# Cross-attention stack on one core: folds of the masked weights per head, 64 rows at a time

## The chip, the cores and the metric

One core of a Trainium2 chip. The metric is the device time of one execution in microseconds (us); of the kernel before there are three executions, with a median of 1576.38 us.

## The reference

Four cross-attention layers run one after the other over x (4 batches, 1024 tokens, 512 features) with one context (4 batches, 64 keys, 1024 features). Layers 0 and 2 ("grouped") have an RMS norm, 16 query heads of 32 and 4 key heads; layers 1 and 3 ("masked") have 16 heads of 64 and a bias on some keys. What matters here is the masked layer:

```python
q = hidden_states @ Wq                     # 512 -> 16 heads of 64
k = encoder_hidden_states @ Wk             # 1024 -> 16 heads of 64
v = encoder_hidden_states @ Wv
logits = einsum('bhqd,bhkd->bhqk', q, k) * 64 ** -0.5 + col_bias
out = einsum('bhqk,bhkd->bhqd', softmax(logits), v)
out = out.transpose(0, 2, 1, 3).reshape(B, HW, 1024) @ Wo + bo + hidden_states
```

The context is short (64 keys), so the kernel multiplies the weights into it once: per head, Wq k gives a matrix of 512 x 64 that turns x straight into logits, and v Wo one of 64 x 512 that turns probabilities straight into the output. These products are the folds.

## The kernel before, in words

Every product is taken in three matmuls: each operand is split into a high part (rounded for the fast matmul type) and a low part (the rest), and high x high, high x low and low x high are summed in a PSUM bank. ScalarE (ACT) writes the high parts, VectorE (DVE) or GpSimd (POOL) subtracts for the low ones.

The program has a first stage and then eight iterations (two pairs of layers, four batches). The first stage and the beginning of the first iteration work through 32 folds, numbered n: 0 to 7 and 16 to 23 are Q folds (Wq times k), 8 to 15 and 24 to 31 are O folds (v times Wo). One step of it, for a pair of heads:

- `m_made(n)` (TensorE, 24 matmuls of 256 columns) makes k or v of two heads for all four batches in a bank, 128 rows of features by 256 columns (batch, key).
- `kv_hi(n)` on ScalarE and `kv_lo(n)` on VectorE copy that bank out, in two halves of 64 rows each. They write to the tile `bd`, a block diagonal: head 0 stands in rows 0 to 63 and head 1 in rows 64 to 127, in different columns, and the rest is zero from a memset at the start. A block diagonal of 128 rows by 512 columns lets one matmul serve both heads of four batches.
- `folding(n)` (TensorE, L364 to L366) fills four banks with three matmuls each, 12 of 128 rows and 512 columns: `OB[2]`, `OB[3]`, `TB`, `MX` (called FB 0 to 3). Half of what it multiplies is zero.
- `taken_out(n)`: ScalarE copies FB 0 and 1 (L693), VectorE FB 2 and 3 (L957), to a staging tile, which has two places (even and odd n).
- `f_store(n)` on the queue of SyncE (SP) sends the four pieces of 256 KB to DRAM (L218 and L220), `s_fm` for Q folds and `s_fn` for O folds. A staging place is free when the store of n - 2 has landed: `taken_out` waits for that.

TensorE runs them shifted: `m_made(n)`, then `folding(n - 1)`. The first 24 folds are done ahead of the first block of tokens ("the first stage" below); folds 24 to 31 are done during it, each step with the logits of one group of tokens: `scores`, `m_made`, `folding` ("the second stage").

```python
for n in range(EARLY):            # first stage
    m_made(n)
    if n > 0:
        folding(n - 1)
for u in range(STEPS):            # second stage
    scores(it, 0, u, True)
    m_made(EARLY + u)
    if u > 0:
        folding(EARLY + u - 1)
```

SyncE's queue is in order and holds all loads of weights and all stores of folds: per n `w_load` (512 KB), `f_store(n - 9)`, `f_load(n - 3)` (256 KB), with the loads of other tiles between. All share the 16 DMA engines of the core. After the folds the eight iterations load the folded weights back through `ring`, 256 KB at a time (L305 for `s_fn`).

Of the kernel before, what the change touches and what calls it, by code (L numbers as in the profile page):

```python
# [7 lines left out]
F32 = mybir.dt.float32  # L8
# [34 lines left out]
def bass_cross_attention_stack(nc, xT, ctxT, wkvM, wkvG, wqG, woG, wqM, woM, normw, bo, masks, idx, xs):  # L43
# [12 lines left out]
    with ctx:  # L56
# [8 lines left out]
        sFN = nc.dram_tensor("s_fn", (PAIRS, BATCH, KC, P, D), F32, kind="Internal").ap()  # L65
# [72 lines left out]
        bd = [foldM[:, :, i, 0:HALF] for i in range(2)]  # L138
# [26 lines left out]
        def staged(n, o):  # L165

            if n % 2 == 0:
                return ring[:, o, :] if n < 8 else X[0][:, o, :]
            if n < EARLY:
                return prob[0][:, 2 + o // 2, (o % 2) * BLK:(o % 2 + 1) * BLK]  # L170
            return wraw[:, o, :]

        def pair(n, part, r):

            rows = slice(64 * r, 64 * r + 64)
            return bd[n % 2][rows, part, :].rearrange("p (b h k) -> p b h k", b=BATCH, h=2)[:, :, r, :]
# [17 lines left out]
        def _(sp):  # L194
# [58 lines left out]
            for n in range(4, MASKED + 9):  # L253
# [17 lines left out]
                if n == 19:  # L271
                    sp.wait_ge(S["zero"], 3)
# [5 lines left out]
                if n == 20:  # L278
                    sp.wait_ge(f_st[0], 4 * 64)
# [7 lines left out]
            sp.wait_ge(f_st[1], 16 * 64)  # L287
            sp.wait_ge(S["ws_lo"], DC)
            sp.dma_start(wraw[:, :, :], woG[0]).then_inc(S["ld_w"], 16)
            sp.wait_ge(f_st[0], 16 * 64)  # L290
            sp.dma_start(X[0][:, :, :], xT[0, 0]).then_inc(S["ld_x0"], 16)

            def body(it, lp, first, last):
# [54 lines left out]
                for t in range(KC):  # L348
                    ring_load(t % 4, sFN[lp, b, t], ("fb_lo", 12 * it + t + 1))
# [10 lines left out]
        def _(pe):  # L360
# [1025 lines left out]
```

## Time and profile before

| what | value |
|---|---|
| median of three executions | 1576.38 us (1576.0 to 1577.24) |
| the profiled execution | 1576.36 us, its span 1574.6 us |
| TensorE busy | 1560.3 us (99%) |
| VectorE, ScalarE, GpSimd busy | 71%, 49%, 56% |
| granted TensorE clock | 1.0 of full speed |

A busy TensorE is one with a matmul in the array; the ends of matmuls are modelled, so pace is read from start to start. The share of the DMA engines is the sum of the times of all packets over 16 engines' time; it can pass 1.0 a little.

### The profile page before, as it was taken

To read this page: it belongs to the slowest core of one execution; us is meant where nothing else is said; L and a number is where in the kernel's file an instruction comes from. 1 tells how busy PE (TensorE), PEld (TensorE's weight loads), DVE (VectorE), ACT (ScalarE), POOL (GpSimd) and SP (SyncE) were. 2 spreads that over 40 slices of the span, in tenths; PEclk is the share of its full clock that TensorE was granted. 3 is DMA by queue.
4 is the path that set the end of the run, shared out by engine and by line. 5 is a ranking of instruction groups with operands and counts; after the bars stand their busy time and mean duration, and the time that the engine had idled before them with its cause. 6 is when DMAs were issued, how large, how long until landed. Compare 5 with 4: busy or idle time off the path is not lost.

```text
span 1574.6 us, 22823 instructions
## 1 busy us (share of the span) xinstructions
PE 1560.3 (99%) x8160; PEld 1325.8 (84%) x8160; DVE 1117.4 (71%) x1825; ACT 771.3 (49%) x1353; POOL 886.7 (56%) x809
## 2 busy tenths in 40 slices
PE   8999999999999999999999999999999999999998
PEld 7998888888888888888888888888888888888887
DVE  6777659765786658765886578666876588657864
ACT  4566556435643465435643564346533564256431
POOL 0523347646864676467664676467646765467531
PEclk9999999999999999999999999999999999999999
DMA  9899562222321331122312232133113232222101
GB/s 346 309 327 374 204 227 93 61 74 94 114 61 34 127 105 51 40 85 77 111 57 74 94 114 61 34 128 109 49 37 94 74 108 55 73 94 87 54 1 54
DMA packets 118431, 171.92 MB, mean 109 GB/s; under 512 B 35760, under 2 KB 69040, under 8 KB 112176
## 3 DMA queue, kind: packets, MB, share of 16 engines
q1 hardware_dynamic: 115424, 153.16, 30.1%
q10 hardware_dynamic: 2736, 16.78, 2.6%
q8 instruction: 66, 1.08, 0.3%
q0 software_dynamic: 160, 0.53, 0.1%
q14 instruction: 45, 0.37, 0.1%
HBM read 118.53 MB, written 51.91 MB: 108 GB/s over the span
## 4 chain that ended last, share of the span: by engine, by line
PE 96%; DMA 2%; DVE 0%; SPq 0%; ACT 0%; issue 0%; ACTq 0%
PE OB L364 17%; PE OB L366 17%; PE OB L365 17%; PE SB L364 10%; PE SB L366 9%; PE SB L365 9%; PE TB L481 5%; PE MX L364 2%; PE MX L366 2%; PE MX L365 2%; PE MX L481 2%; PE SB L464 1%; PE OB L379 1%; DMA s_fn<-x 1%; PE OB L382 0%; DMA s_fm<-prob 0%
## 5 line engine op out<-in xcount | busy, mean ns | idle before, releaser
L1244 POOL TENSOR_TENSOR prob<-prob,small 128x512 f32<-128x512 f32 x256 | 277.8, 1087 | 283.6 <-DVE small L1036 283.5
L1238 POOL TENSOR_TENSOR prob<-prob,small 128x512 f32<-128x512 f32 x128 | 136.3, 1065 | 153.1 <-DVE small L1011 153.1
L778 ACT ACTIVATE pT<-TB 128x512 fp32r<-128x512 f32 x192 | 113.9, 593 | 217.1 <-PE TB L481 216.9
L364 PE MATMUL OB<-pT,foldN 128*128 128x512 f32 x512 | 205.0, 400 | 0.0
L364 PE MATMUL SB<-foldM,xhl 128*128 128x512 f32 x512 | 200.4, 391 | 0.8 <-issue 0.6
L365 PE MATMUL OB<-pT,foldN 128*128 128x512 f32 x512 | 199.8, 390 | 0.0
L366 PE MATMUL OB<-pT,foldN 128*128 128x512 f32 x512 | 199.8, 390 | 0.0
L366 PE MATMUL SB<-foldM,xhl 128*128 128x512 f32 x512 | 199.7, 390 | 0.0
L365 PE MATMUL SB<-foldM,xhl 128*128 128x512 f32 x512 | 199.3, 389 | 0.0
L1017 DVE SCALAR_TENSOR_TENSOR prob<-SB,aux 128x512 f32<-128x512 f32 x128 | 87.4, 682 | 152.8 <-PE SB L366 152.8
L918 DVE TENSOR_TENSOR pT<-TB,pT 128x512 fp32r<-128x512 f32 x192 | 128.9, 671 | 88.1 <-ACT pT L778 87.3
L762 ACT ACTIVATE prob<-prob 128x512 f32<-128x512 f32 x128 | 80.6, 630 | 182.2 <-DVE prob L1023 181.1
L1011 DVE TENSOR_REDUCE small<-prob 128x8 f32<-128x512 f32 x128 | 87.4, 682 | 89.4 <-ACT prob L771 88.0
L771 ACT ACTIVATE prob<-SB 128x512 f32<-128x512 f32 x128 | 76.5, 598 | 118.0 <-PE SB L366 115.2
L1023 DVE TENSOR_TENSOR prob<-prob,small 128x512 f32<-128x512 f32 x128 | 123.6, 966 | 4.5
L1252 POOL TENSOR_TENSOR xqhl<-ring,xqhl 128x512 fp32r<-128x512 f32 x64 | 82.6, 1300 | 72.0 <-ACT xqhl L700 72.0
L364 PEld LDWEIGHTS SB<-foldM,xhl 128*128 128x128 f32 x512 | 96.1, 188 | 24.9 <-POOL xhl L1273 3.6
L481 PE MATMUL TB<-ident,prob 128*128 128x128 f32 x768 | 115.0, 272 | 1.0 <-DVE pT L918 1.0
L366 PEld LDWEIGHTS OB<-pT,foldN 128*128 128x128 f32 x512 | 96.1, 188 | 21.0
L366 PEld LDWEIGHTS SB<-foldM,xhl 128*128 128x128 f32 x512 | 96.1, 188 | 20.2
L365 PEld LDWEIGHTS SB<-foldM,xhl 128*128 128x128 f32 x512 | 96.1, 188 | 19.6
L481 PEld LDWEIGHTS TB<-ident,prob 128*128 128x128 f32 x768 | 94.1, 140 | 21.5 <-issue 1.4
(159 smaller groups left out, 4112.7 us busy)
## 6 DMA issues: line engine op xcount, KB each, us to landing
prob<-in_wkvM_dram SPq DMA_DIRECT2D x32, 512.0 KB, 6.9
ring<-s_fm SPq DMA_DIRECT2D x64, 256.0 KB, 4.9
ring<-s_fn SPq DMA_DIRECT2D x64, 256.0 KB, 2.6
out_dram<-x ACTq DMA_DIRECT2D x15, 1024.0 KB, 3.9
s_fm<-prob SPq DMA_DIRECT2D x32, 256.0 KB, 5.1
wraw<-in_wqG_dram SPq DMA_DIRECT2D x8, 1024.0 KB, 8.7
s_fn<-x SPq DMA_DIRECT2D x32, 256.0 KB, 5.1
ring<-in_xT_dram SPq DMA_DIRECT2D x32, 256.0 KB, 3.4
```

The costliest lines, as they stand in the source:

```text
L364: pe.matmul(out, a_hi, b_hi, start=start, stop=False)
L365: pe.matmul(out, a_hi, b_lo, start=False, stop=False)
L366: return pe.matmul(out, a_lo, b_hi, start=False, stop=stop)
L481: last = pe.transpose(out[:, tt * P:(tt + 1) * P], pr[:, tt, t * P:(t + 1) * P], ident[:, :])
L778: act.activation(pT[:, t % 2, 0, :], t_bank(ph, t)[:, :], ACT.Copy).then_inc(S["pt_hi"], 1)
L918: return dve.tensor_tensor(out, psum, hi.bitcast(F32), ALU.subtract)
L1011: dve.reduce_max(hmax[u % 2], own, AX_X).then_inc(S["maxed"], 1)
L1017: dve.scalar_tensor_tensor(out=own, in0=bank, scalar=M_SCALE, in1=row, op0=ALU.mult, op1=ALU.add).then_inc(S["biased"], 1)
L1023: dve.tensor_tensor(own, own, hmax[u % 2].unsqueeze(2).broadcast_to([P, HH, KEYS]), ALU.subtract).then_inc(S["evac"], 1)
L1238: pool.tensor_tensor(own, own, hmax[u % 2].unsqueeze(2).broadcast_to([P, HH, KEYS]), ALU.subtract).then_inc(S["evac"], 1)
L1244: pool.tensor_tensor(own, own, rsum[u % 2].unsqueeze(2).broadcast_to([P, HH, KEYS]), ALU.mult).then_inc(S["normed"], 1)
L1252: pool.tensor_tensor(xqhl[:, 1, c % 2, :], ring[:, c, :], xqhl[:, 0, c % 2, :].bitcast(F32), ALU.subtract).then_inc(S["x_lo"], 1)
```

## The change

- The block diagonal goes, with its four memsets and one count of the semaphore `zero`. `kv_hi` and `kv_lo` copy the bank as it is, one instruction of 128 x 256 each in place of two of 64 x 256.
- A fold now takes each head by itself: the operands are rows 0 to 63 for one head and rows 64 to 127 for the other, and matmuls of the two row groups alternate, each into a bank of its own (FB 0 and 1, then FB 2 and 3). A Q fold is 24 matmuls of 64 rows and 256 columns, an O fold 12 of 64 rows and 512 columns.
- A pair of banks is signalled once; ScalarE then copies the first of them and VectorE the second, at the same time. For Q folds these copies put the two heads' columns side by side in runs of 64.
- A fold is stored in two pieces of 512 KB in place of four of 256 KB, in a new layout of `s_fn`; its load back takes two DMAs of 64 rows in place of one of 128.

```diff
@@ -62,7 +62,7 @@
 
 
         sFM = nc.dram_tensor("s_fm", (PAIRS, KC, DC, P, BATCH, P), F32, kind="Internal").ap()
-        sFN = nc.dram_tensor("s_fn", (PAIRS, BATCH, KC, P, D), F32, kind="Internal").ap()
+        sFN = nc.dram_tensor("s_fn", (PAIRS, KC, BATCH // 2, 2, P, D), F32, kind="Internal").ap()
         sKG = nc.dram_tensor("s_kg", (PAIRS, BATCH, 2, P, KEYS), F32, kind="Internal").ap()
         sVG = nc.dram_tensor("s_vg", (PAIRS, BATCH, KEYS, 2, P), F32, kind="Internal").ap()
         sAux = nc.dram_tensor("s_aux", (PAIRS, P, AUX), F32, kind="Internal").ap()
@@ -135,7 +135,7 @@
         whl = [flatN[:, i * 2048:(i + 1) * 2048].rearrange("p (s c m) -> p s c m", s=2, c=CC) for i in range(4)]
         f32 = [X[1][:, i, :] for i in range(4)]
         fhl = [pT[:, i, :, :] for i in range(2)]
-        bd = [foldM[:, :, i, 0:HALF] for i in range(2)]
+        kv = [foldM[:, :, i, 0:BATCH * KEYS] for i in range(2)]
         stK = [xqhl[:, lp, 0, :].rearrange("p (s n) -> p s n", s=2) for lp in range(PAIRS)]
         stV = [xqhl[:, lp, 1, :].rearrange("p (h s n) -> p h s n", h=2, s=2) for lp in range(PAIRS)]
         kG4 = kG[:, :, :].rearrange("p s (j n) -> p s j n", j=KVH)
@@ -162,18 +162,20 @@
                 return bank[:, 0:BATCH * KEYS], stK[lp][:, 0], stK[lp][:, 1]
             return bank[:, 0:P], stV[lp][:, i - 1, 0], stV[lp][:, i - 1, 1]
 
-        def staged(n, o):
+        def staged(n):
 
             if n % 2 == 0:
-                return ring[:, o, :] if n < 8 else X[0][:, o, :]
+                return ring if n < 8 else X[0]
             if n < EARLY:
-                return prob[0][:, 2 + o // 2, (o % 2) * BLK:(o % 2 + 1) * BLK]
-            return wraw[:, o, :]
-
-        def pair(n, part, r):
-
-            rows = slice(64 * r, 64 * r + 64)
-            return bd[n % 2][rows, part, :].rearrange("p (b h k) -> p b h k", b=BATCH, h=2)[:, :, r, :]
+                return prob[0][:, 2:4, :].rearrange("p a (o n) -> p (a o) n", n=BLK)
+            return wraw
+
+        def own(n, i, r):
+
+            if n // KC % 2 == 0:
+                flat = staged(n)[:, 2 * i:2 * i + 2, :].rearrange("p o (b h k) -> p (o b) h k", b=BATCH, h=2)
+                return flat[:, :, r, :], FB[2 * i + r][:, :].rearrange("p (ob k) -> p ob k", k=KEYS)
+            return staged(n)[:, 2 * i + r, :], FB[2 * i + r][:, :]
 
         def t_bank(ph, t):
 
@@ -209,15 +211,14 @@
 
             def f_store(n):
                 lp, t = n // (2 * KC), n % KC
-                for o in range(4):
-                    if o < 2:
-                        sp.wait_ge(S["ev_a"], 2 * n + o + 1)
+                for i in range(2):
+                    sp.wait_ge(S["ev_a"], 2 * n + i + 1)
+                    sp.wait_ge(S["ev_d"], 2 * n + i + 1)
+                    if n // KC % 2 == 0:
+                        dst = sFM[lp, t, 2 * i:2 * i + 2].rearrange("o p b n -> p o (b n)")
                     else:
-                        sp.wait_ge(S["ev_d"], 2 * n + o - 1)
-                    if n // KC % 2 == 0:
-                        sp.dma_start(sFM[lp, t, o].rearrange("p b n -> p (b n)"), staged(n, o)).then_inc(f_st[n % 2], 16)
-                    else:
-                        sp.dma_start(sFN[lp, o, t], staged(n, o)).then_inc(f_st[n % 2], 16)
+                        dst = sFN[lp, t, i].rearrange("r p d -> p r d")
+                    sp.dma_start(dst, staged(n)[:, 2 * i:2 * i + 2, :]).then_inc(f_st[n % 2], 16)
 
             def g_store(lp, i):
                 sp.wait_ge(S["taken"], g_step(lp, i) + 1)
...
@@ -346,7 +347,10 @@
                     sp.wait_ge(S["ws_lo"], 8 * it + 8)
                     sp.dma_start(wraw[:, :, :], wqG[nxt]).then_inc(S["ld_w"], 16)
                 for t in range(KC):
-                    ring_load(t % 4, sFN[lp, b, t], ("fb_lo", 12 * it + t + 1))
+                    sp.wait_ge(S["fb_lo"], 12 * it + t + 1)
+                    for r in range(2):
+                        sp.dma_start(ring[64 * r:64 * r + 64, t % 4, :],
+                                     sFN[lp, t, b // 2, r, 64 * (b % 2):64 * (b % 2) + 64, :]).then_inc(ld_ring[t % 4], 16)
 
             for it in range(ITS):
                 body(it, it // BATCH, it == 0, it == ITS - 1)
@@ -397,21 +401,25 @@
                 last.then_inc(S["made"], 1)
 
             def folding(n):
-                if n == 0:
-                    pe.wait_ge(S["zero"], 3)
                 pe.wait_ge(S["taken"], m_step(n) + 1)
                 pe.wait_ge(S["f_lo"], n + 1)
-                w, kv = fhl[n % 2], bd[n % 2]
-                for o in range(4):
-                    cut = slice(o * P, (o + 1) * P)
-                    if n > 0 and o < 2:
-                        pe.wait_ge(S["ev_a"], 2 * n + o - 1)
-                    elif n > 0:
-                        pe.wait_ge(S["ev_d"], 2 * n + o - 3)
-                    if n // KC % 2 == 0:
-                        last = three(FB[o][:, :], w[:, 0, cut], w[:, 1, cut], kv[:, 0, :], kv[:, 1, :], True, True)
-                    else:
-                        last = three(FB[o][:, :], kv[:, 0, cut], kv[:, 1, cut], w[:, 0, :], w[:, 1, :], True, True)
+                w, x = fhl[n % 2], kv[n % 2]
+                parts = ((0, 0), (0, 1), (1, 0))
+                for i in range(2):
+                    if n > 0:
+                        pe.wait_ge(S["ev_a"], 2 * n + i - 1)
+                        pe.wait_ge(S["ev_d"], 2 * n + i - 1)
+                    for a in range(2 if n // KC % 2 == 0 else 1):
+                        for m, (p, q) in enumerate(parts):
+                            for r in range(2):
+                                rows = slice(64 * r, 64 * r + 64)
+                                if n // KC % 2 == 0:
+                                    cut = slice((2 * i + a) * P, (2 * i + a + 1) * P)
+                                    last = pe.matmul(FB[2 * i + r][:, 256 * a:256 * a + 256], w[rows, p, cut], x[rows, q, :],
+                                                     start=(m == 0), stop=(m == 2))
+                                else:
+                                    last = pe.matmul(FB[2 * i + r][:, :], x[rows, p, i * P:(i + 1) * P], w[rows, q, :],
+                                                     start=(m == 0), stop=(m == 2))
                     last.then_inc(S["folded"], 1)
 
             for i in range(GROUP):
...
@@ -669,32 +681,28 @@
             def f_hi(n):
                 act.wait_ge(f_in[n % 4], 16 * (n // 4 + 1))
                 if n >= 2:
-                    act.wait_ge(S["folded"], 4 * (n - 1))
+                    act.wait_ge(S["folded"], 2 * (n - 1))
                 act.activation(fhl[n % 2][:, 0, :], f32[n % 4], ACT.Copy).then_inc(S["f_hi"], 1)
 
             def kv_hi(n):
                 act.wait_ge(S["made"], m_step(n) + 1)
-                if n == 0:
-                    act.wait_ge(S["zero"], 3)
                 if n >= 2:
-                    act.wait_ge(S["folded"], 4 * (n - 1))
-                for r in range(2):
-                    src = OB[m_step(n) % 2][64 * r:64 * r + 64, 0:BATCH * KEYS].rearrange("p (b k) -> p b k", b=BATCH)
-                    last = act.activation(pair(n, 0, r), src, ACT.Copy)
-                last.then_inc(S["kv_hi"], 1)
+                    act.wait_ge(S["folded"], 2 * (n - 1))
+                act.activation(kv[n % 2][:, 0, :], OB[m_step(n) % 2][:, 0:BATCH * KEYS], ACT.Copy).then_inc(S["kv_hi"], 1)
 
             def taken_out(n):
-                for o in range(2):
-                    act.wait_ge(S["folded"], 4 * n + o + 1)
-                    if n >= 2 and o == 0:
-                        act.wait_ge(f_st[n % 2], 64 * (n // 2))
-                    if n == EARLY + 1 and o == 0:
+                for i in range(2):
+                    act.wait_ge(S["folded"], 2 * n + i + 1)
+                    if n >= 2 and i == 0:
+                        act.wait_ge(f_st[n % 2], 32 * (n // 2))
+                    if n == EARLY + 1 and i == 0:
                         act.wait_ge(S["ws_lo"], DC)
-                    act.activation(staged(n, o), FB[o][:, :], ACT.Copy).then_inc(S["ev_a"], 1)
+                    to, out = own(n, i, 0)
+                    act.activation(to, out, ACT.Copy).then_inc(S["ev_a"], 1)
 
             def x_hi(it, ph, c, first):
                 a = 2 * it + ph
-                act.wait_ge(ld_ring[c], 16 * (6 * it + (ph + 1 if first else 2 * ph + 1)))
+                act.wait_ge(ld_ring[c], 16 * (8 * it + (ph + 1 if first else 2 * ph + 1)))
                 if not (first and ph == 0 and c < 2):
                     act.wait_ge(S["qchunk"], 4 * a + c - 1)
                 act.activation(xqhl[:, 0, c % 2, :], ring[:, c, :], ACT.Copy).then_inc(S["x_hi"], 1)
...
@@ -942,19 +949,17 @@
 
             def kv_lo(n):
                 dve.wait_ge(S["kv_hi"], n + 1)
-                for r in range(2):
-                    src = OB[m_step(n) % 2][64 * r:64 * r + 64, 0:BATCH * KEYS].rearrange("p (b k) -> p b k", b=BATCH)
-                    last = lo_part(pair(n, 1, r), src, pair(n, 0, r))
-                last.then_inc(S["taken"], 1)
+                lo_part(kv[n % 2][:, 1, :], OB[m_step(n) % 2][:, 0:BATCH * KEYS], kv[n % 2][:, 0, :]).then_inc(S["taken"], 1)
 
             def taken_out(n):
-                for o in range(2, 4):
-                    dve.wait_ge(S["folded"], 4 * n + o + 1)
-                    if n >= 2 and o == 2:
-                        dve.wait_ge(f_st[n % 2], 64 * (n // 2))
-                    if n == EARLY + 1 and o == 2:
+                for i in range(2):
+                    dve.wait_ge(S["folded"], 2 * n + i + 1)
+                    if n >= 2 and i == 0:
+                        dve.wait_ge(f_st[n % 2], 32 * (n // 2))
+                    if n == EARLY + 1 and i == 0:
                         dve.wait_ge(S["ws_lo"], DC)
-                    dve.tensor_copy(staged(n, o), FB[o][:, :]).then_inc(S["ev_d"], 1)
+                    to, out = own(n, i, 1)
+                    dve.tensor_copy(to, out).then_inc(S["ev_d"], 1)
 
             for h in range(2):
                 dve.wait_ge(S["cx_hi"], h + 1)
```

How the instructions stand: SyncE and TensorE of both kernels, with names as in the program. On TensorE, the first Q fold (fold 0) of the kernel before, between two `m_made` (rows `OB0<-xhl,foldN`; a name's right side is moving tile, stationary tile):

```order
49 L364 MATMUL OB0<-xhl,foldN 128x256
50 L365 MATMUL OB0<-xhl,foldN 128x256
51 L366 MATMUL OB0<-xhl,foldN 128x256
52 L364 MATMUL OB2<-foldM,pT 128x512
53 L365 MATMUL OB2<-foldM,pT 128x512
54 L366 MATMUL OB2<-foldM,pT 128x512
55 L364 MATMUL OB3<-foldM,pT 128x512
56 L365 MATMUL OB3<-foldM,pT 128x512
57 L366 MATMUL OB3<-foldM,pT 128x512
```

Three matmuls per bank, bank after bank; `TB` and `MX` follow in the same way. The same place after the change:

```order
50 L369 MATMUL OB0<-xhl,foldN 128x256
51 L370 MATMUL OB0<-xhl,foldN 128x256
52 L418 MATMUL OB2<-foldM,pT 128x256
53 L418 MATMUL OB3<-foldM,pT 128x256
54 L418 MATMUL OB2<-foldM,pT 128x256
55 L418 MATMUL OB3<-foldM,pT 128x256
56 L418 MATMUL OB2<-foldM,pT 128x256
57 L418 MATMUL OB3<-foldM,pT 128x256
58 L418 MATMUL OB2<-foldM,pT 128x256
```

Twelve matmuls now alternate between `OB2` and `OB3`, then twelve between `TB` and `MX`. An O fold after the change, on TensorE (fold 8; before it had the rows of the first excerpt with `pT,foldM`):

```order
439 L421 MATMUL OB2<-pT,foldM 128x512
440 L421 MATMUL OB3<-pT,foldM 128x512
441 L421 MATMUL OB2<-pT,foldM 128x512
442 L421 MATMUL OB3<-pT,foldM 128x512
443 L421 MATMUL OB2<-pT,foldM 128x512
444 L421 MATMUL OB3<-pT,foldM 128x512
```

Six matmuls of full width fill each pair of banks, twelve a fold as before. SyncE's queue in the first stage, before:

```order
50 L202 DMA prob1<-in_wkvM_dram 128x1024
51 L220 DMA s_fn<-x0 128x512 x4
52 L208 DMA x1<-in_woM_dram 128x512
53 L202 DMA prob1<-in_wkvM_dram 128x1024
54 L220 DMA s_fn<-prob0 128x512 x4
```

And after the change:

```order
50 L204 DMA prob1<-in_wkvM_dram 128x1024
51 L221 DMA s_fn<-x0 128x2x512 x2
52 L210 DMA x1<-in_woM_dram 128x512
53 L204 DMA prob1<-in_wkvM_dram 128x1024
54 L221 DMA s_fn<-prob0 128x2x512 x2
```

The order of loads and stores is the same; a fold's store is two instructions.

## Rows read from the trace of the kernel before

**Rows 1.** The page's head and parts 1 and 2.
```profile
span 1574.6 us, 22823 instructions
...
PE 1560.3 (99%) x8160; PEld 1325.8 (84%) x8160; DVE 1117.4 (71%) x1825; ACT 771.3 (49%) x1353; POOL 886.7 (56%) x809
...
PEclk9999999999999999999999999999999999999999
```
**Rows 2.** The page's part 4, the chain that ended last.
```profile
PE 96%; DMA 2%; DVE 0%; SPq 0%; ACT 0%; issue 0%; ACTq 0%
```
**Rows 3.** Timeline of TensorE: start, us, engine, line, output, moving and stationary tile.
```profile
102.24 0.40 PE L364 MATMUL OB<-pT,foldM 128*128 128x512 f32 x1
...
104.98 0.28 PE L364 MATMUL OB<-xhl,foldN 128*128 128x256 f32 x1
...
107.86 0.40 PE L364 MATMUL OB<-pT,foldM 128*128 128x512 f32 x1
...
192.42 0.40 PE L364 MATMUL OB<-pT,foldM 128*128 128x512 f32 x1
...
195.16 0.28 PE L364 MATMUL SB<-kG,foldM 128*128 128x256 f32 x1
...
195.88 0.28 PE L364 MATMUL OB<-xhl,foldN 128*128 128x256 f32 x1
...
198.76 0.40 PE L364 MATMUL OB<-pT,foldM 128*128 128x512 f32 x1
```
**Rows 4.** Windows: stretch, length, engines' busy us, clock, DMA share, GB/s.
```profile
20.00:36.00 16.00, 16.00 (x104) 14.57 (x103) 12.16 (x20) 9.54 (x17) 0.00 (x0) 1.00 1.03 400
36.00:48.00 12.00, 12.00 (x79) 11.05 (x78) 4.50 (x8) 4.39 (x9) 0.00 (x0) 1.00 0.61 207
48.00:74.00 26.00, 26.00 (x176) 24.04 (x176) 19.73 (x29) 15.72 (x29) 19.61 (x30) 1.00 0.99 340
74.00:119.00 45.00, 45.00 (x291) 41.07 (x289) 34.89 (x47) 28.36 (x51) 11.74 (x18) 1.00 0.99 332
119.00:160.00 41.00, 40.22 (x245) 35.67 (x244) 29.76 (x45) 26.49 (x49) 11.31 (x16) 1.00 1.02 373
...
180.00:226.00 46.00, 46.00 (x289) 41.62 (x288) 35.32 (x63) 30.63 (x56) 18.49 (x17) 1.00 0.63 223
```
**Rows 5.** Timeline of ScalarE and TensorE, what ended their idle time before.
```profile
118.47 1.09 ACT L693 ACTIVATE prob<-OB 128x512 f32<-128x512 f32 x2 [2.94 <-DMA s_fn<-prob]
...
160.56 1.08 ACT L693 ACTIVATE prob<-OB 128x512 f32<-128x512 f32 x2 [2.79 <-DMA s_fm<-prob]
...
125.85 0.47 PE L364 MATMUL OB<-foldM,pT 128*128 128x512 f32 x1 [0.78 <-ACT x L693]
```
**Rows 6.** Timeline of TensorE, eight matmuls of one column.
```profile
705.01 0.95 PE L464 MATMUL SB<-small,sqsum 128*128 128x1 f32 x8
```
**Rows 7.** Windows of two steps of the second stage.
```profile
193.42:199.76 6.34, 6.34 (x44) 5.85 (x43) 5.35 (x10) 4.61 (x9) 2.23 (x3) 1.00 0.50 182
199.76:206.10 6.34, 6.34 (x44) 5.85 (x43) 4.34 (x9) 3.79 (x8) 2.66 (x3) 1.00 0.45 168
```
**Rows 8.** Groups of instructions up to 180 us, by form; copies out of a bank.
```profile
L683 ACT ACTIVATE foldM<-OB 64x256 fp32r<-64x256 f32 x51 | 19.3, 378 | 28.6 <-PE OB L366 28.3
...
L723 ACT ACTIVATE xqhl<-OB 128x256 fp32r<-128x256 f32 x2 | 0.8, 384 | 5.9 <-PE OB L379 5.9
```
**Rows 9.** Timeline around the end of the second stage, ScalarE and TensorE.
```profile
231.20 0.63 ACT L717 ACTIVATE wqo<-wraw 128x512 fp32r<-128x512 f32 x1 [3.34 <-DMA wraw<-in_woG_dram]
...
234.23 0.63 PE L481 MATMUL TB<-ident,prob 128*128 128x128 f32 x4 [1.02 <-DVE pT L918]
```
**Rows 10.** Timeline of SyncE's queue, issues: a store of a fold, loads back.
```profile
100.89 2.53 SPq L220 DMA_DIRECT2D s_fn<-x  x4
...
444.90 23.88 SPq L305 DMA_DIRECT2D ring<-s_fn  x8
```
**Rows 11.** Waits after 240 us: who waited for whom, us in total, times, longest.
```profile
ACT foldN L786 <- DMA ring<-s_fn: 35.2, 8, 4.5
```

More of the change, by code:

```diff
@@ L271, in _ @@
                 if n == 19:
-                    sp.wait_ge(S["zero"], 3)
+                    sp.wait_ge(S["zero"], 2)
                     for i in range(PAIRS):
@@ L278, in _ @@
                 if n == 20:
-                    sp.wait_ge(f_st[0], 4 * 64)
+                    sp.wait_ge(f_st[0], 4 * 32)
                 if 20 <= n < 20 + DC:
@@ L286, in _ @@
                         sp.dma_start(ring[:, c, :], xT[0, 1, :, c, :]).then_inc(ld_ring[c], 16)
-            sp.wait_ge(f_st[1], 16 * 64)
+            sp.wait_ge(f_st[1], 16 * 32)
             sp.wait_ge(S["ws_lo"], DC)
             sp.dma_start(wraw[:, :, :], woG[0]).then_inc(S["ld_w"], 16)
-            sp.wait_ge(f_st[0], 16 * 64)
+            sp.wait_ge(f_st[0], 16 * 32)
             sp.dma_start(X[0][:, :, :], xT[0, 0]).then_inc(S["ld_x0"], 16)
@@ L447, in q_bound @@
                             elif j == 2:
-                                pe.wait_ge(S["ev_a"], 2 * MASKED if ph else 2 * EARLY)
+                                pe.wait_ge(S["ev_a"], (2 * MASKED if ph else 2 * EARLY) - 1)
+                            elif j == 3:
+                                pe.wait_ge(S["ev_d"], (2 * MASKED if ph else 2 * EARLY) - 1)
                         elif c == 0:
@@ L471, in transposes @@
                 if first and ph == 1 and t == 0:
-                    pe.wait_ge(S["ev_d"], 2 * MASKED)
+                    pe.wait_ge(S["ev_a"], 2 * MASKED)
                 elif ph == 3 and t == 1:
@@ L511, in product @@
                     pe.wait_ge(S["ld_vg"], 64 * (it + 1))
-                if t == 0 and ph == 1 and not first:
+                if t == 0 and ph == 1 and first:
+                    pe.wait_ge(S["ev_d"], 2 * MASKED)
+                elif t == 0 and ph == 1:
                     pe.wait_ge(S["pt_lo"], 8 * (k - 1))
-                elif t % 2 == 0 and not (t == 0 and first and ph == 1):
+                elif t % 2 == 0:
                     pe.wait_ge(S["ot_lo"], 4 * a + t // 2)
@@ L784, in part_hi @@
             def part_hi(it, i, first):
-                act.wait_ge(ld_ring[i % 4], 16 * (6 * it + (2 if i < 4 and not first else 3 + i // 4)))
+                if i < 4:
+                    act.wait_ge(ld_ring[i % 4], 16 * (8 * it + (3 if first else 2)))
+                else:
+                    act.wait_ge(ld_ring[i % 4], 16 * (8 * it + 2 * (1 + i // 4)))
                 act.activation(fold_part(i, 0), ring[:, i % 4, :], ACT.Copy).then_inc(S["fold_hi"], 1)
@@ L819, in body @@
                     if first and u == 0:
-                        act.wait_ge(f_st[1], 64 * EARLY // 2)
+                        act.wait_ge(f_st[1], 32 * EARLY // 2)
                     copied(it, 0, u)
@@ L922, in _ @@
             dve.memset(small[:, 12:16], -0.5).then_inc(S["idented"], 1)
-            for i in range(2):
-                for part in range(2):
-                    last = dve.memset(bd[i][:, part, :].bitcast(F32), 0.0)
-            last.then_inc(S["zero"], 1)
             dve.memset(kG[:, :, :].bitcast(F32), 0.0).then_inc(S["zero"], 1)
```

## The prediction

> **What bounds the kernel now.** I read the page's head and its slices first: TensorE is busy for 99% of the span, at a granted clock of 1.00 (its 2.4 GHz level) in every slice [rows 1]. The chain that ended last says the same, TensorE 96% and DMA 2% [rows 2]. So a change pays where it takes time off TensorE, and only as far as nothing else is late at that place. The change touches matmuls in two stretches alone: the first stage, from about 20 to 160 us with 24 folds, and the second, from 172 to 223 us with 8. From there on TensorE's work is the same.
>
> Next I read TensorE's pace from start to start. A fold starts at 102.24, the next `m_made` at 104.98, the next fold at 107.86 [rows 3]: 2.74 us for 12 matmuls of 512 columns (0.228 each), 2.88 us for 24 of 256 columns (0.120 each), 5.62 us a step. In the second stage a fold from 192.42 to 195.16 and 0.72 us of logits come together with 2.88 us of `m_made`: 6.34 us from 192.42 to 198.76 [rows 3]. All 32 folds cost 32 x 2.74 = 87.7 us of TensorE.
>
> Last I read the windows of those stretches for what else is full. The 16 DMA engines are: their share is 1.03, 0.61, 0.99, 0.99 and 1.02 in the five stretches from 20 to 160 us [rows 4]. Stores are already late there: ScalarE waits 2.94 us for one at 118.47 and 2.79 us at 160.56, and at 125.85 this reaches TensorE, which stands 0.78 us because a bank had not been copied out [rows 5]. In the second stage the share is 0.63 [rows 4] and TensorE has no idle time. So the first stage is bound by TensorE and, hardly less, by DMA; the second by TensorE alone. This split decides the sum.
>
> **The folds on TensorE.** No row shows a matmul of 64 rows, so I bound it. Upper end: the two row groups take turns. Then a Q fold is 24 x 0.120 = 2.88 us and an O fold 12 x 0.228 = 2.74 us: nothing gained. Lower end: they run side by side and weight loads hide. Then a Q fold is 12 x 0.120 = 1.44 us and an O fold 6 x 0.228 = 1.37 us. Between them stands the loading of weights, one per matmul. The nearest row is eight matmuls of a single column with 128 x 128 weights: 0.95 us in all [rows 6], of which some 0.25 us is the last one's own time, so (0.95 - 0.25) / 7 = 0.10 us from start to start, and next to nothing of it is multiplying. If loads follow one another at that pace, a Q fold is 24 x 0.10 = 2.4 us (loads bind), an O fold max(1.37, 12 x 0.10 = 1.2) = 1.37 us (multiplying binds). I take these two: side by side, with loads in turn, since the row measures loads alone.
>
> The Trainium skill, "TensorE: Matmul & The Clock Gate", section "LDWEIGHTS (loading the stationary operand)", says that a load's time goes by its columns, not its rows, so half the rows do not make it shorter; at its 128 / 1.2 = 107 ns a Q fold would be an estimated 2.6 us. The trace's 0.10 us agrees, though at full height.
>
> Each fold is also entered and left once. The first matmul of a fold after a stop shows 0.47 us, one without a stop 0.40 [rows 3, 5]; I charge 0.08 us for each turn, 0.16 per fold. So a Q fold becomes 2.56 us (0.18 less) and an O fold 1.53 (1.21 less).
>
> **First stage.** TensorE alone would give 16 x 0.18 + 8 x 1.21 = 12.6 us. But the bytes do not change, and stores keep their 2 KB runs. The engines worked 16 x 1.03 + 12 x 0.61 + 26 x 0.99 + 45 x 0.99 + 41 x 1.02 = 135.9 us in these 140 us [rows 4]. At the best share held for long, 1.03, that takes 131.9 us: room for 8.1 us. Of it 12 x (1.03 - 0.61) = 5.0 us is the hole from 36 to 48 us, where loads wait for TensorE's first steps; it closes only by what the three folds before it save, 0.5 us. That leaves 3.1 + 0.5 = 3.6 us for the stage; the other 9 us of TensorE's gain turn into waits for stores, seen as folds waiting for banks. Bounds: 0 (the late stores eat it all) and 8.1 us.
>
> **Second stage.** 8 x 1.21 = 9.7 us, if nothing is late next. A step becomes 6.34 - 1.21 = 5.13 us. VectorE is busy 5.35 us in a step with a weight split and 4.34 in one without [rows 7]. It loses one of its two copies of 64 x 256: on ScalarE such a copy is 378 ns and one of 128 x 256 is 384 [rows 8], so half the instructions are half the time, about 0.4 us on either engine. 5.35 - 0.4 = 4.95 us fits under 5.13, barely; ScalarE's 4.61 fits well. Stores there need 0.63 x 46 = 29 us of the engines in some 37 us. Bounds: 8 x (6.34 - 5.35) = 7.9 us if VectorE stops the steps, 8 x 1.37 = 11 us with free turns.
>
> **The rest.** The memsets at the start go while TensorE waits for its first load: nothing. Copies out of a bank are four per fold as before, now two at a time; their runs of 64 I price like the rows before. A store's issue takes SyncE 2.53 us for four instructions [rows 10], about half for two, which helps its queue and is in no sum. At the end of the second stage ScalarE waits 3.34 us for the next weights, which are asked for once the last store has landed, and TensorE loses 1.02 us [rows 9]; a last piece of 512 KB lands later than one of 256, I charge 0.5 us. In the iterations each load of `s_fn` is two instructions: eight loads spread over 23.88 us on SyncE [rows 10] become sixteen, and each may land about 0.6 us (a quarter of 2.53) later. ScalarE waits for them 35.2 us in 8 places [rows 11] while TensorE goes on, so the cover is there; without it the price would be 8 x 0.6 = 5 us.
>
> **Sum.** 3.6 + 9.7 - 0.5 = 12.8 us off the profiled execution's 1576.36, which is the median but for 0.02 us: 1563.6, say 1564 us.
>
> **Rivals.**
>
> *The row groups take turns.* Nothing overlaps, and each fold pays its turns: Q folds 2.88 + 0.16 = 3.04 (0.30 more), O folds 2.90 (0.16 more). 16 x 0.30 + 8 x 0.16 + 8 x 0.16 = 7.4 us: 1584 us. For it: no row shows two matmuls in the array side by side. Against: both operands and both banks differ between neighbours. It decides from the point where a pair of O matmuls starts more than 0.44 us after the pair before (0.228 each, less the turns).
>
> *The turn between full and half height is dear.* If the array must run empty at each, a turn costs what a matmul lasts beyond its pace: 0.40 - 0.228 = 0.17 us [rows 3], 0.34 per fold. Q folds then give 2.74 - 2.74 = 0, O folds 1.03. Second stage 8.2 us, first stage 2 us (the eight O folds lie where the share is 0.99: 45 x 0.04 = 1.8): 1576.4 - 10.2 + 0.5 = 1567 us. The Trainium skill, "TensorEngine Tiling (Array Packing)", section "Key Properties", says that a change of tiling mode drains TensorE. No row here shows a change of mode; it is why this case has a chance of its own.
>
> *Loads overlap too.* Q folds 1.44 + 0.16 = 1.60, 1.14 less. With DMA as the ceiling the first stage gives its 8.1 us and the second 9.7: 1559 us. If the engines' share were no ceiling, 16 x 1.14 + 8 x 1.21 = 27.9 us there: 1539 us. Against the last: stores were late at shares of 1.02.
>
> **How the numbers follow.** Forecast 0.55 (1564, its own range 1559 to 1569), dear turns 0.17 (1567), loads overlap 0.12 (1559, a third of that 1539), turns taken 0.16 (1584). About 0.2%, some 3 us, is what a measurement of this kernel can tell from no change. Faster by more: the first three cases less a little for those that come out small, 0.81; within: 0.05; slower: most of the last, 0.14. The range for 8 in 10 reaches from 1547, part of the way to the case without a ceiling, to 1577, where most of the last case is left out.
>
> **What would show it.** In the trace after: two fold matmuls on different banks that start within some 0.1 us of each other; O folds near 1.5 us and Q folds near 2.5 us from first start to the next `m_made`; steps of the second stage near 5.1 us; longer waits of ScalarE and VectorE for `s_fm` and `s_fn` in the first stage, TensorE idle before folds there, DMA share 1.03 or more from 74 to the stage's end; TensorE unchanged after the second stage. Wrong if O folds last 2.7 us, if Q folds fall to 1.6, or if the first stage is shorter by far more than 8 us.

## The result, and the profile after

The changed kernel takes 1570.77 us (1568.8 to 1571.71), the kernel before in the same runs 1576.78 us; the ratio is 0.996 (95% interval 0.9948 to 0.9972). Forecast were 1564 us: faster, as said, but by 6.0 us where the sum had 12.8.

The head of the page after, and the chain that ended last:

```profile
span 1568.8 us, 23264 instructions
...
PE 1538.6 (98%) x8352; PEld 1304.0 (83%) x8352; DVE 1101.2 (70%) x1789; ACT 754.4 (48%) x1321; POOL 886.3 (56%) x809
...
PEclk9998999999999999999999999999999999999999
...
PE 91%; DMA 5%; DVE 1%; issue 1%; ACT 1%; POOL 0%; SPq 0%; ACTq 0%; DVEq 0%; POOLq 0%
```

Against [rows 1, 2]: TensorE lost 21.7 us of busy time, yet the span lost 5.8. DMA's part of the chain grew from 2% to 5%, and in one slice of the page, from 118 to 157 us, the granted clock is under 0.9 (digit 8 in the row `PEclk`). Most of the time saved was given back as waiting, and four starts on TensorE say where. In the timeline of the kernel before, the first `m_made`, the first q matmul of block 0 (end of the first stage), the first q matmul of block 1 (end of the second) and the norm matmuls after it:

```profile
16.32 0.36 PE L364 MATMUL OB<-xhl,foldN 128*128 128x256 f32 x1
...
159.76 0.40 PE L364 MATMUL OB<-xqhl,wqo 128*128 128x512 f32 x1
...
223.24 0.39 PE L364 MATMUL OB<-xqhl,wqo 128*128 128x512 f32 x1
...
238.13 0.94 PE L464 MATMUL SB<-small,sqsum 128*128 128x1 f32 x8
```

The same four after the change:

```profile
17.01 0.36 PE L368 MATMUL OB<-xhl,foldN 128*128 128x256 f32 x1
...
154.61 0.79 PE L368 MATMUL OB<-xqhl,wqo 128*128 128x512 f32 x1
...
210.54 0.49 PE L368 MATMUL OB<-xqhl,wqo 128*128 128x512 f32 x1
...
232.21 0.95 PE L474 MATMUL SB<-small,sqsum 128*128 128x1 f32 x8
```

| stretch | before | after | difference |
|---|---|---|---|
| to the first `m_made` | 16.32 | 17.01 | +0.7 |
| first stage | 143.44 | 137.60 | -5.8 |
| second stage, with block 0's q | 63.48 | 55.93 | -7.6 |
| q of block 1, "the tail" | 14.89 | 21.67 | +6.8 |
| all the rest | 1336.47 | 1336.59 | +0.1 |

At 210.54 us the kernel is 12.7 us ahead, almost what was forecast in all. The tail then gives 6.8 of it back. (The 0.7 us at the start is scatter of this execution: in the other traces of the changed program the first `m_made` starts between 15.9 and 16.3 us.)

**The folds.** TensorE's timeline of a Q fold after the change (before: 12 matmuls of 0.228 each, [rows 3]):

```profile
27.62 0.98 PE L418 MATMUL OB<-foldM,pT 64*128 64x256 f32 x12
28.43 0.28 PE L418 MATMUL TB<-foldM,pT 64*128 64x256 f32 x1
28.44 0.28 PE L418 MATMUL MX<-foldM,pT 64*128 64x256 f32 x1
28.55 0.28 PE L418 MATMUL TB<-foldM,pT 64*128 64x256 f32 x1
28.55 0.28 PE L418 MATMUL MX<-foldM,pT 64*128 64x256 f32 x1
...
29.24 0.39 PE L368 MATMUL OB<-xhl,foldN 128*128 128x256 f32 x1
...
32.30 0.98 PE L418 MATMUL OB<-foldM,pT 64*128 64x256 f32 x12
```

Two matmuls on two banks start within 0.01 us, a pair every 0.12 (the two `OB` banks stand merged in one row). The fold takes 1.62 us (27.62 to 29.24), the next `m_made` 3.06 (to 32.30) where it took 2.88. O folds take 1.57 us: 174.93 to 176.50 below, and a step of the second stage 5.35 us.

```profile
174.93 0.97 PE L421 MATMUL OB<-pT,foldM 64*128 64x512 f32 x6
...
176.50 0.39 PE L368 MATMUL SB<-kG,foldM 128*128 128x256 f32 x1
...
180.28 0.96 PE L421 MATMUL OB<-pT,foldM 64*128 64x512 f32 x6
```

**The tail.** SyncE's issues at that place in the kernel before:

```profile
219.39 2.37 SPq L220 DMA_DIRECT2D s_fn<-x  x4
222.03 2.46 SPq L220 DMA_DIRECT2D s_fn<-wraw  x4
226.26 0.33 SPq L289 DMA_DIRECT2D wraw<-in_woG_dram  x1
```

After the change, SyncE's issues, then ScalarE's and TensorE's timeline, then windows of the tail (columns as in [rows 4]):

```profile
208.85 1.05 SPq L221 DMA_DIRECT2D s_fn<-x  x2
211.06 0.95 SPq L221 DMA_DIRECT2D s_fn<-wraw  x2
217.59 0.35 SPq L290 DMA_DIRECT2D wraw<-in_woG_dram  x1
...
222.50 0.63 ACT L725 ACTIVATE wqo<-wraw 128x512 fp32r<-128x512 f32 x1 [7.20 <-DMA wraw<-in_woG_dram]
...
225.53 1.09 PE L491 MATMUL TB<-ident,prob 128*128 128x128 f32 x4 [4.89 <-DVE pT L929]
...
210.54:220.60 10.06, 10.06 (x49) 8.03 (x47) 2.27 (x5) 2.62 (x6) 3.80 (x4) 1.00 0.67 236
220.60:225.53 4.93, 0.04 (x2) 0.03 (x1) 0.69 (x1) 2.67 (x5) 1.80 (x2) 0.91 0.99 382
225.53:232.21 6.68, 6.68 (x19) 5.42 (x20) 2.77 (x4) 3.40 (x6) 4.45 (x4) 0.55 0.93 296
```

The last two folds have no `m_made` between them and now take little more than half the time, so their stores, 2 MB, are issued later against TensorE's work: the first 1.7 us before the end of the second stage (210.54 - 208.85), where it had been 3.9 us (223.24 - 219.39). The next weights (woG) are asked for only when the last of these stores has landed, since fold 31 is staged in their place: 7.05 us after the stage's end (217.59 - 210.54), where it had been 3.02 (226.26 - 223.24). ScalarE's queue stands 7.20 us at them, where it stood 3.34 [rows 9]. Behind it in that queue is the copy `pT` that TensorE needs. TensorE stands 4.89 us, and then has a granted clock of 0.55, near its 1.2 GHz level. The price in parts: 4.93 - 1.02 = 3.9 us of standing, and 6.68 us for work that took 238.13 - 234.23 = 3.90 us at full clock [rows 9], 2.8 us more.

The 4.03 us by which woG comes later have two parts. Windows from the end of the second stage to the end of the stores, before (one row) and after (two):

```profile
223.24:225.80 2.56, 2.56 (x13) 2.12 (x12) 1.78 (x4) 0.00 (x0) 0.00 (x0) 1.00 0.98 373
```

```profile
210.54:215.35 4.81, 4.81 (x25) 3.99 (x24) 1.59 (x5) 2.62 (x6) 1.23 (x2) 1.00 1.00 370
215.35:217.10 1.75, 1.75 (x12) 1.44 (x11) 0.68 (x1) 0.00 (x0) 1.75 (x3) 1.00 0.07 20
```

With all 16 DMA engines at work the stores outlast the second stage by 4.81 us in place of 2.56, so 2.25 us come from the later start of the stores. Then, for 1.75 us, the share is 0.07, about one engine of 16, which still works off its packets while the others are done. In this trace a load of 16 KB of the program's own code (queue `instruction` on the page) starts among the stores, at 214.54 us, and takes 0.92 us; in the kernel before it falls at 217.0 us, where no store runs. In the traces of e2, e3, e4 and e10 such a load also falls among these stores and one engine also ends last; in e9, with the old folds, neither is so. That the code load is what makes the engine late is likely, but no run tests it.

**The first stage.** Late stores were forecast there, and the rows show them. SyncE's issues of the `vG` loads, ScalarE's longest wait for a store, and the fold behind it:

```profile
95.47 7.33 SPq L242 DMA_DIRECT2D vG<-s_vg  x4
...
112.78 0.60 ACT L701 ACTIVATE prob<-OB 128x512 f32<-128x512 f32 x1 [5.34 <-DMA s_fn<-prob]
...
113.63 1.65 PE L418 MATMUL OB<-foldM,pT 64*128 64x256 f32 x12 [3.97 <-DVE prob L962]
...
20.00:154.61 134.61, 121.31 (x1082) 111.03 (x1080) 88.39 (x124) 72.60 (x130) 41.71 (x61) 0.96 1.00 358
```

The fold waits for a copy by VectorE, which waits for the same store. TensorE stands 13.3 of 134.6 us in the stage, and the share of the DMA engines is 1.00. After the 3.97 us the clock is low here too, 0.50: that fold lasts 2.86 us (to 116.49), not 1.62.

### The profile page after: what moved, and what is told of

It reads as the page before. It is cut to its first block, busy times and chain, and to the rows that moved or that the text cites. A ratio compares the mean times of both kernels' runs of the same rounds, so it can differ in the third digit from the quotient of the medians.

```text
span 1568.8 us, 23264 instructions
## 1 busy us (share of the span) xinstructions
PE 1538.6 (98%) x8352; PEld 1304.0 (83%) x8352; DVE 1101.2 (70%) x1789; ACT 754.4 (48%) x1321; POOL 886.3 (56%) x809
## 4 chain that ended last, share of the span: by engine, by line
PE 91%; DMA 5%; DVE 1%; issue 1%; ACT 1%; POOL 0%; SPq 0%; ACTq 0%; DVEq 0%; POOLq 0%
PE OB L368 16%; PE OB L370 15%; PE OB L369 15%; PE SB L368 10%; PE SB L370 9%; PE SB L369 9%; PE TB L491 5%; PE MX L368 2%; PE MX L370 2%; PE MX L369 2%; PE MX L491 2%; DMA s_fn<-x 2%; DMA s_fn<-prob 1%; DMA s_fm<-prob 1%; PE SB L474 1%
```

## The experiments

### Is the tail made by the late weights? (e1, e2, e4)

e1 stages folds 29 and 31 in another tile, so that woG can be loaded early:

```diff
+            if n >= EARLY + 4:
+                h = 2 * (n // 2 % 2)
+                return prob[1][:, h:h + 2, :].rearrange("p a (o n) -> p (a o) n", n=BLK)
             return wraw
...
                 if n >= 9:
                     f_store(n - 9)
+                if n == 38:
+                    sp.wait_ge(f_st[1], 14 * 32)
+                    sp.wait_ge(S["ws_lo"], DC)
+                    sp.dma_start(wraw[:, :, :], woG[0]).then_inc(S["ld_w"], 16)
...
             sp.wait_ge(f_st[1], 16 * 32)
-            sp.wait_ge(S["ws_lo"], DC)
-            sp.dma_start(wraw[:, :, :], woG[0]).then_inc(S["ld_w"], 16)
...
```

(and ScalarE waits twice more, before it writes to the new place and before that is used again.)

> The last two O folds of odd number (29 and 31) are staged in prob[1] instead of wraw, so the output weights of the first grouped layer (woG) are loaded into wraw after the store of fold 29 is issued and no longer after the last store has landed. Theory 1 (after the second stage TensorE stands because ScalarE's queue stands at woG, whose load waits for the last store): the 7.20 us wait of ScalarE and the 4.89 us idle of TensorE go, the granted clock stays at 1.00, and from the first q matmul of block 1 to the norm matmuls it takes 13.9 us (14.89 of the kernel before less its 1.02 of idle) instead of 21.7: 7.8 us off, 1563 us. Theory 2 (what is late there is the DMA engines themselves, full with the last stores and the next block's loads): TensorE stands at another load, and the time stays within 2 us of 1570.8.

Measured: 1560.81 us, ratio 0.9901 (0.9886 to 0.9916). The window of the tail, in its trace:

```profile
208.46:222.28 13.82, 13.82 (x69) 11.42 (x68) 5.25 (x10) 8.46 (x17) 10.15 (x9) 1.00 0.76 268
```

13.82 us without idle time, at full clock: theory 1, with the number that it gave for the tail. (The time is 2 us under the expected; in this profile the tail starts 2.1 us earlier, at 208.46. In e2's, whose program is the change's up to there, it starts 1.4 us earlier, at 209.13, so most of this may be scatter.)

e2 leaves the late load and only takes it out of the way of others in ScalarE's queue:

```diff
                 pt_hi(it, 1, 0)
-                ws_hi(it, DC)
+                if not first:
+                    ws_hi(it, DC)
                 x_hi(it, 1, 3, first)
                 pt_hi(it, 1, 1)
-                ws_hi(it, DC + 1)
+                if not first:
+                    ws_hi(it, DC + 1)
                 pt_hi(it, 1, 2)
                 ot_hi(2 * it, 0)
+                if first:
+                    ws_hi(it, DC)
+                    ws_hi(it, DC + 1)
                 ws_hi(it, DC + 2)
```

(`first` is the first iteration.)

> Only ScalarE's order at the start of block 1 in the first iteration is changed: the two high parts of woG that it takes first come after the copies that TensorE waits for. woG still lands some 12 us after the second stage's end. Theory 1 in its narrow form (the weights are not needed yet, they only block the queue): woG lands at 222.5 in that trace, the q matmuls end near 224.4, so nothing is missed: 1563 us, the same as with early weights. Theory 1 in its wide form (the products that need the weights then wait for them): TensorE stands later, at the first products with wqo, for 2 to 4 us: 1566 to 1568 us.

Measured: 1561.49 us, 0.9902 (0.9887 to 0.9917), the same as e1, and the same tail of 13.82 us (209.13 to 222.95) though woG is issued as late as before, 7.00 us after the second stage. So the weights were not needed yet: the narrow form. What cost the tail 21.67 - 13.82 = 7.85 us was an in-order queue standing at something that others had to pass. The rest of the 9.3 us by which the time fell is in the earlier start, which no run explains.

e4 goes back to four pieces per fold:

```diff
...
-                    sp.dma_start(dst, staged(n)[:, 2 * i:2 * i + 2, :]).then_inc(f_st[n % 2], 16)
+                    for r in range(2):
+                        o = 2 * i + r
...
+                        sp.dma_start(dst, staged(n)[:, o, :]).then_inc(f_st[n % 2], 16)
```

(`dst` is the place of one piece; the counts of the stores follow.)

> The changed kernel with its folds stored in four pieces of 256 KB as in the kernel before, each pair issued when both of its banks are copied. If the larger pieces make the last store land late: woG is asked for 2 to 4 us sooner after the second stage and the time is 1566 to 1569 us. If the last two folds are only closer together (the same bytes in less time): no more than 1 us, 1570 to 1572 us, or slower by what the doubled issues cost SyncE in the first stage.

Measured: 1569.42 us, 0.9952 (0.9937 to 0.9967). In its trace woG is issued at 217.10 us, 6.70 after the second stage's end at 210.40; with two pieces it was 7.05 (7.00 to 7.08 in the traces of e2, e3 and e10). The size of the piece, which the forecast had charged with 0.5 us, is worth 0.35 there; the time lies between the two ranges expected and is not told apart from the change.

### Where does the folds' gain come from? (e3, e8)

e3 puts the two heads one after the other in the program:

```diff
-                    for a in range(2 if n // KC % 2 == 0 else 1):
-                        for m, (p, q) in enumerate(parts):
-                            for r in range(2):
+                    for r in range(2):
+                        for a in range(2 if n // KC % 2 == 0 else 1):
+                            for m, (p, q) in enumerate(parts):
```

> The same matmuls, but within each pair of banks all of the first head's rows first, then all of the second's. If the gain is that neighbours in different row groups and banks run side by side: a fold goes back to 2.74 to 2.9 us of multiplying plus some 0.36 us for its turns, 0.3 to 0.5 us a step more than the kernel before in 32 steps, and the end of the second stage is like that of the kernel before: 1584 to 1592 us. If the gain came from elsewhere (copies of 128 x 256, half the store issues): about 1571 us as before this edit.

Measured: 1569.56 us, 0.9953 (0.9937 to 0.997): the time of the second case, but not for its reason. Copies and issues are not the cause, as e8 below shows; the order did not do what I thought. An O fold in its trace:

```profile
80.91 0.97 PE L421 MATMUL OB<-pT,foldM 64*128 64x512 f32 x6
81.71 0.39 PE L421 MATMUL TB<-pT,foldM 64*128 64x512 f32 x1
81.72 0.39 PE L421 MATMUL MX<-pT,foldM 64*128 64x512 f32 x1
81.94 0.39 PE L421 MATMUL TB<-pT,foldM 64*128 64x512 f32 x1
81.95 0.39 PE L421 MATMUL MX<-pT,foldM 64*128 64x512 f32 x1
...
82.50 0.38 PE L368 MATMUL OB<-xhl,foldN 128*128 128x256 f32 x1
```

In the program three matmuls on `TB` stand ahead of the three on `MX`; on the chip the first on `MX` starts 0.01 us after the first on `TB`, before the second. The O fold lasts 1.59 us, as in the change (1.57). A Q fold, with six matmuls a head in a row, lasts 1.97 in place of 1.62: there the overlap is partly lost.

e8, on e1's version, lets both heads read the same 64 rows, so that one row group does all and the second head's folds are left out:

```diff
-                                rows = slice(64 * r, 64 * r + 64)
+                                rows = slice(0, 64)
```

> On top of the version with folds 29 and 31 staged in prob[1]: both heads' matmuls read rows 0 to 63, so they share one row group; banks, counts, copies and stores stay as they are, and the second head's folds are left out (the first head's stand in their place). If the gain is two row groups at work side by side: a Q fold takes 24 x 0.12 + 0.18 = 3.06 us and an O fold 12 x 0.228 + 0.2 = 2.94 us, some 1.4 us a step more than with two groups in the second stage, and the whole is 1578 to 1590 us. If neighbours overlap for another reason (two banks, half the rows): folds stay at 1.6 us, 1561 us.

Measured: 1588.18 us, 1.0076 (1.0061 to 1.0091), 27 us over e1. A Q and an O fold, each with the next matmul of another kind, in its trace:

```profile
27.99 1.69 PE L423 MATMUL OB<-foldM,pT 64*128 64x256 f32 x12
...
29.64 0.28 PE L423 MATMUL MX<-foldM,pT 64*128 64x256 f32 x1
29.76 0.28 PE L423 MATMUL TB<-foldM,pT 64*128 64x256 f32 x1
...
31.04 0.38 PE L373 MATMUL OB<-xhl,foldN 128*128 128x256 f32 x1
...
79.27 1.65 PE L426 MATMUL OB<-pT,foldM 64*128 64x512 f32 x6
...
82.21 0.39 PE L373 MATMUL OB<-xhl,foldN 128*128 128x256 f32 x1
```

In the Q fold one start every 0.12 us where it was a pair; 3.05 and 2.94 us a fold, as worked out. So it is two row groups at work that halves a fold. Half the rows alone make a fold longer than the 2.74 us of the block diagonal.

### What holds the first stage? (e5, e6, e7, e11)

All on e1's version, 1560.81 us. e5 makes the runs of a store 4 KB:

```diff
-        sFN = nc.dram_tensor("s_fn", (PAIRS, KC, BATCH // 2, 2, P, D), F32, kind="Internal").ap()
+        sFN = nc.dram_tensor("s_fn", (PAIRS, KC, BATCH // 2, P, 2, D), F32, kind="Internal").ap()
```

(and `s_fm` likewise, with their loads.)

> On top of the version with folds 29 and 31 staged in prob[1] (1560.8 us): the layouts of s_fm and s_fn are turned so that a store's runs are 4 KB instead of 2 KB, same bytes and same pieces; in the trace a packet of 2 KB takes 84 ns of an engine and one of 4 KB 159 ns. If the first stage is bound by the DMA engines: a fold's store costs 512 x 84 / 16 = 2.69 us before and 256 x 159 / 16 = 2.54 us now, 24 x 0.15 = 3.5 us less, 1557 us. If the stage is held by single late moments (small packets, issue) or by TensorE: within 1.5 us of 1560.8.

Measured: 1560.80 us, 0.9897 (0.9883 to 0.9912): no difference. So some 3.5 us less of the engines' time for stores, by the times of their packets, bought nothing: that this time binds, as I had it, is not borne out.

e6 moves the loads of `kG` and `vG`:

```diff
-                if n == 19:
+                if n == 31:
...
-                if n == 21:
+                if n == 33:
```

> On top of the version with folds 29 and 31 staged in prob[1] (1560.8 us): the loads of kG and vG, whose runs are short and whose four issues of vG hold SyncE's queue for over 7 us, are moved from the middle of the first stage to its end and behind it. In that trace TensorE stands 9 us before the folds from 98 to 127 us (longest 4.12), the moment of these loads. If they are the cause (queue held and engines taken): 3 to 6 us less, about 1556.5 us. If the stores' bytes are the limit, the waits come back later in the stage: at most 1.5 us less.

Measured: 1554.07 us, 0.9858 (0.9842 to 0.9875), 6.7 us less. Windows of the same stretch, e1 above and e6 below:

```profile
92.00:128.00 36.00, 26.76 (x231) 24.05 (x229) 19.05 (x28) 17.11 (x32) 16.66 (x26) 0.95 1.00 351
```

```profile
92.00:128.00 36.00, 33.58 (x310) 30.39 (x311) 26.13 (x36) 21.57 (x40) 18.16 (x26) 1.00 1.04 401
```

TensorE is busy 6.8 us more, at full clock, and the engines move 401 GB/s in place of 351 at nearly the same share. Where the bytes are lost shows in the change's own trace, in a window for the 7.33 us in which SyncE issues the `vG` loads and one for what follows:

```profile
95.47:102.80 7.33, 6.65 (x55) 6.04 (x54) 4.86 (x6) 3.49 (x7) 1.59 (x2) 1.00 1.04 369
102.80:108.00 5.20, 3.93 (x32) 3.32 (x31) 2.94 (x5) 3.35 (x6) 1.71 (x2) 1.00 0.73 122
```

While the queue is held, the engines still have earlier work and move 369 GB/s; after that, with little issued behind and the short packets under way, they move 122 GB/s at a share of 0.73.

e7 has both edits, e5's and e6's.

> Both edits on the version with folds 29 and 31 staged in prob[1]. If both act on the same limit (the DMA engines' time in the first stage), their gains add until TensorE's own pace binds, 24 x 4.68 us a step: about 1553 us. If each only moves the wait, about 1558 us or more.

Measured: 1553.76 us, 0.9852 (0.9838 to 0.9867), e6's time: the wider runs add nothing there either.

e11 asks what it is in those loads: it leaves them in the stage, but on GpSimd's queue (`vG` likewise).

```diff
-                    kg_load(0)
...
-                    vg_load(0)
...
+            for r in range(4):
+                pool.dma_start(kG4[32 * r:32 * r + 32, :, :, KEYS * r:KEYS * (r + 1)].bitcast(F32),
...
```

> On top of the version with folds 29 and 31 staged in prob[1] (1560.8 us): the first loads of kG and vG stay in the middle of the first stage, with the same runs and bytes, but GpSimd's queue issues them, so SyncE's queue is not held. Moving them to the end of the stage gave 1554.07 us. If what hurts is SyncE's queue (7.33 us for four issues, with the stores behind them): 1554 to 1556 us here too. If what hurts is the time that their short packets take of the engines: 1559 to 1562 us, as with early loads on SyncE. Half of each: about 1557.5.

Measured: 1555.52 us, 0.9867 (0.9851 to 0.9884), most of e6's gain, as expected if SyncE's queue is what hurts: four issues that hold it for 7.33 us, with every store behind them. But the run does not settle it, since two more things changed. The packets are not the same: e1's trace has 3460 of under 512 bytes in the stretch of these loads (84 to 108 us), e11's has 245 (120 to 131 us). And GpSimd came to these loads at 120.05 us, where SyncE had come to them at 84.71 and 93.86. Shown is that these loads at that place on SyncE's queue cost 5 to 7 us; how much of it is the held queue and how much the short packets stays open.

### Would the kernel before have gained as much? (e9, e10)

e9 gives the kernel before the edits of e2 and e6, e10 gives them to the changed kernel.

> The kernel before, with the two remedies that helped the changed one: ScalarE takes the first two high parts of woG after the copies that TensorE waits for, and the loads of kG and vG stand at the end of the first stage. If the two late moments were made by the faster folds (the kernel before had cover for both): only its own idle time can go, 1.02 us before the transposes at 234 and 0.78 us before a fold at 125.85, so 1574.5 to 1576. If both edits help whatever the folds do: 1560 to 1567 us, and the gain of some 17 us is not the change's.

> The changed kernel with these same two edits and nothing else (folds 29 and 31 staged in wraw as in the change). If the tail costs only what ScalarE's queue blocks and the middle only what the loads of kG and vG hold up, it equals the version with early woG and later loads: 1554 us, 22 to 23 us under the kernel before. If the two are tied (a shorter first stage makes the tail later), 1556 us or more.

Measured: e9 1573.47 us, 0.9982 (0.9973 to 0.999); e10 1554.41 us, 0.9861 (0.9846 to 0.9876). The two edits are worth 3.0 us before the change (more than the 2 us at most that were expected) and 16.4 us after it, so what they mend was mostly made late by the faster folds. With both late moments out of the way the change is worth 1573.47 - 1554.41 = 19.1 us, three times what it showed by itself. e10, e7 and e6 are not told apart; they beat the changed kernel by some 16 us and the kernel before by some 22.

## Why the prediction was wrong

- **What bounds the kernel:** right. TensorE's time behind the tail is the same to 0.1 us, and the two stages behaved differently, as the DMA shares said.
- **The folds:** side by side, as forecast, but wrong in both terms of the price. Q folds were priced at 24 loads of weights in turn, 2.4 us; they take 1.62 with their entry, a pair every 0.12, so loads do not go in turn across row groups (the third rival). The turns were priced at 0.16 us and cost about 0.36: a Q fold lasts 1.62 us for 12 x 0.12 = 1.44, and the `m_made` behind it 3.06 for 2.88. That is the second rival's size (0.34). The Trainium skill, "TensorEngine Tiling (Array Packing)", section "Key Properties", says that a change of tiling mode drains TensorE. The trace agrees, with some 0.18 us on either side of a Q fold. Net, an O fold saves 6.34 - 5.35 = 0.99 us a step, not 1.21, and a Q fold 5.62 - 4.68 = 0.94, not 0.18. In the first stage that is 16 x 0.94 + 8 x 0.99 = 23 us of TensorE's work in place of 12.6; the stage got only 5.8 us shorter.
- **First stage:** near in size by luck (forecast 3.6 us with bounds 0 and 8.1, measured 5.8). TensorE's gain did turn into waits for stores. But the reason given, a ceiling of the engines' share at 1.03, fell: a share near 1.0 was read as full, and e6 moved 401 GB/s where e1 moved 351 at 1.00. What cost most there were the `kG` and `vG` loads in the middle of SyncE's queue, 6.7 us (e6), which the sum does not have.
- **Second stage:** forecast 9.7 us, measured 7.6, mostly for the turns (8 x 0.99 = 7.9). VectorE stayed just under the step: 5.26 us busy in the step from 174.93 to 180.28.
- **The tail:** the step that failed. It was priced at 0.5 us, for a larger last piece, and took 6.8. The row was there: ScalarE waited 3.34 us for woG and TensorE 1.02 [rows 9], so the cover was already used up. I moved the whole picture earlier, as if it kept its shape. But the last two folds halve while their 2 MB of stores do not, so the load that waits for them comes 7.05 us after TensorE's work in place of 3.02: 2.25 of the 4.03 us for their later start, 1.75 for one DMA engine that finished last. The size of the last piece, the only cause that was priced, is worth 0.35 of them (e4). And I did not price what a longer stop of TensorE does to its clock, 2.8 of the 6.8 us.
- **The iterations:** right. Their loads in two pieces cost nothing that shows (0.1 us); ScalarE's wait for them grew from 35.2 [rows 11] to 39.5 us, and TensorE did not see it.

## What to carry to other kernels

When a stretch of the busiest engine gets shorter, go to its end and to each wait in it that already shows a little idle time, and ask what of the chain behind that wait does not get shorter: stores and loads do not, and once a cover is used up, every further microsecond is paid. In an in-order queue put last what is needed last; two edits that each moved one such wait were worth 16.4 us here, and 3.0 before the folds were fast. A DMA share near 1.0 is no proof that the engines are the limit: read the GB/s beside it, and look at which queue issues, and what it stands at.

## What the runs showed of the hardware

- Matmuls of different row groups need not strictly alternate in the program: with three on one bank ahead of three on the other (e3), both banks' first ones start within 0.01 us. With six ahead of six part of the overlap is lost (1.97 us in place of 1.62). The Trainium skill, "TensorE: Matmul & The Clock Gate", Part 3, "The mechanism", says that matmuls start and end in program order. This trace differs, since by the recorded starts a later one starts before the second and third of the other group, and the 1.59 us of the fold, against 2.94 in one row group (e8), bear it out.
- After TensorE had stood for 4.89 us its granted clock was 0.55 over the next 6.7 us, and matmuls of 512 columns started every 0.43 us in place of 0.228; after 3.97 us a fold took 2.86 in place of 1.62. The 1.02 us of the kernel before left it at 1.00.
- Four loads of 64 KB with short runs held the queue that issued them for 7.33 us while stores were under way, 4.17 us in the kernel before. GpSimd issued the same four in 2.72 us (e11), with far fewer short packets and at another moment.
- A transfer over 16 DMA engines lands when its last engine is done: in the tail one of them worked 1.75 us longer than the others (share 0.07), and the load that waited for the stores waited for it.
